# Turning the quantized rows by DMA within SBUF instead of on TensorE

## The chip, the cores and the metric

The kernel runs on all 8 cores of one Trainium2 chip. Every core holds 16 of the 128 sequences and works on them alone, without exchange. The metric is the device time in microseconds of the slowest core. Engines are named as in the profile: PE (TensorE), DVE (VectorE), ACT (ScalarE), POOL (GpSimd) and SP, the engine on whose queue this kernel issues all its DMAs.

## What is computed

```python
h = tok(x, conv_w, conv_b, ln1_g, ln1_b, ln2_g, ln2_b)   # x (128, 250, 256) -> h (128, 125, 256): conv of
                                                         # pairs of steps, layernorm, skip, gelu, layernorm
h = h + attn(_layernorm(h), qk, ov)                      # causal attention within a sequence of 125 rows
h = h + ffn(_layernorm(h), w_gate, w_up, w_down)

def _weight_quant(w):
    scale = 1.0 / jnp.clip(jnp.mean(jnp.abs(w)), 1e-05)
    return jnp.clip(jnp.round(w * scale), -1.0, 1.0) / scale
def _act_quant(x):
    scale = 127.0 / jnp.clip(jnp.max(jnp.abs(x), axis=-1, keepdims=True), 1e-05)
    return jnp.clip(jnp.round(x * scale), -128.0, 127.0) / scale
def ffn(x, w_gate, w_up, w_down):                        # inner width 1024
    gate = silu(act_quant(x) @ weight_quant(w_gate).T)
    up = act_quant(x) @ weight_quant(w_up).T
    return act_quant(gate * up) @ weight_quant(w_down).T
```

The change lies in the last line: `u` = gate * up is quantized per row and multiplied by the third ternary weight.

## The kernel before

Rows of a sequence (125) lie on partitions, channels on columns. The 16 sequences go in 8 pairs (p) through the convolution, the norms and attention, and one by one (i) through the feed-forward part. Every step has a name and a number, such as `u_round:3`. What sets the order is written out by hand: four tables at the top of the file (`TENSOR_ORDER`, `VECTOR_ORDER`, `SCALAR_ORDER`, `GPSIMD_ORDER`) list the steps of PE, DVE, ACT and POOL, one after the other, and every engine runs its table in order. A step on another engine is waited for by a semaphore (`done(stage, n)`), so an engine that waits holds all that stands behind. SP issues the loads in a fixed order and then, in a loop over the pairs, waits for `add_ffn` and stores the output rows.

The feed-forward part of one sequence runs like this. `q_round` rounds the normed rows, `turn_q` (PE) turns them, `copy_qT` (ACT or DVE) copies them out of PSUM. `make_gate` and `make_up` (PE, L1016) write `gate_ps` and `up_ps`, of which there is one each, so `make_gate:i+1` waits for `silu:i` and `make_up:i+1` for `times_up:i`. `silu` (ACT, L580) writes `u`, a ring of four buffers of 125 x 1024 f32. On DVE `times_up` (L838) multiplies `up_ps` in, `u_max` (L843) takes the largest magnitude of each row, and `u_top`, `u_inv` work on single columns. On POOL `u_scale` (L429) and `u_round` (L446) follow: `u_round` multiplies by the scale and adds a constant (`ROUNDER`), so that the lower half of each f32 word holds the rounded value as 16 bits. Sequence 15 has `u_scale` and `u_round` on DVE (L869).

Then `turn_u` (PE, L1037) transposes the eight 125 x 128 blocks of those halves into a PSUM bank, and `copy_uT` takes the constant off and writes `uT`, bf16, two buffers: on ACT (L587) for 11 sequences, on DVE (L876) for sequences 0, 2, 3, 4 and 15. `down` (PE, L1046) is eight matmuls of `uT` with the third weight, and `ffn_scale` with `add_ffn`, or `add_ffn` on DVE alone (L882), scale the result and add it to the rows. The PSUM banks that are not `gate_ps` or `up_ps` are a ring of four (`ring`) that the steps of PE take in turn.

Other names that occur below: `hT_hi` (ACT or DVE) and `hT_lo` (POOL, L414) split the turned rows of a pair for attention, `stats_3`, `moments_a` and `shift_a` are parts of layernorms, `q_scale` (L823) is the scale for `q_round`, `add_att` adds the attention's result, `neg_max` and `mask_scores` belong to the softmax. `w_raw` are the f32 weights as loaded, 2048 columns for each of three matrices; `weight_round` (DVE) is their last reader.

## Time and profile before

| | before |
|---|---|
| median of 2 runs | 168.85 us (168.43 to 169.27) |
| the profiled execution | 169.92 us, its slowest core's span 168.1 us |
| busy in the span | PE 141.1, DVE 134.4, POOL 125.1, ACT 111.8 us |
| HBM read, written | 13.04 MB, 2.05 MB |

One execution is profiled, on its slowest core; times count from the first instruction of its span. The page gives the busy time of each engine over the whole span and in 40 slices. In the first third the input loads set the pace. From about 100 us on the feed-forward part of one sequence runs beside the attention of later pairs, and from about 140 us alone. The sums of the whole span mix these stages, so the rows below are read by stretch.

### The profile page before, as it was taken

The page shows a single profiled execution, that of the slowest core. Times are in us where ns is not written, and L with a number is a line of the kernel's source. Part 1 is how long each engine was busy: PE and PEld are TensorE (multiplying, and loading weights), DVE is VectorE, ACT ScalarE, POOL GpSimd, SP SyncE. Part 2 cuts the span into 40 slices and gives each one's busy share as a digit, 9 for nine tenths or more (in the row PEclk, how much of TensorE's full clock was granted, in tenths as well). Part 3 has the DMA queues.
Part 4 walks back from the last instruction along what each step waited for, and adds up shares of the span by engine and source line. Part 5 has one row for each costly group of instructions (what it writes and reads, how often), then busy time and mean ns, then how long its engine had stood idle before and what let it go on. Part 6 is the DMA issues. An engine that isn't in the chain of part 4 may idle for free.

```text
span 168.1 us, 3140 instructions; the slowest of 8 cores (165.2 to 168.1 us)
## 1 busy us (share of the span) xinstructions
PE 141.1 (84%) x910; PEld 116.5 (69%) x910; DVE 134.4 (80%) x368; ACT 111.8 (66%) x220; POOL 125.1 (74%) x215
## 2 busy tenths in 40 slices
PE   6739967399366996794999699999999999999991
PEld 6528856378254885693989468888887666777881
DVE  0020899529977799879968999999999999999971
ACT  3000010736589697595879869999997969897770
POOL 4001695475998988999889997788865977999850
PEclk9996999879955799999599999999999999999999
DMA  4979999999995000000000000000001020012114
GB/s 105 177 196 286 242 246 260 236 324 407 262 229 127 16 2 0 6 0 0 0 0 4 0 0 0 8 0 0 4 16 47 0 61 6 21 39 65 61 34 151
DMA packets 5370, 15.28 MB, mean 91 GB/s; under 512 B 797, under 2 KB 1431, under 8 KB 4970
## 3 DMA queue, kind: packets, MB, share of 16 engines
q1 hardware_dynamic: 5354, 15.09, 34.4%
q8 instruction: 7, 0.11, 0.3%
q14 instruction: 9, 0.07, 0.1%
HBM read 13.04 MB, written 2.05 MB: 90 GB/s over the span
## 4 chain that ended last, share of the span: by engine, by line
PE 45%; DMA 14%; POOL 10%; DVE 9%; SPq 9%; issue 8%; ACT 3%; DVEq 0%; ACTq 0%; POOLq 0%
DMA x_sb<-in_x_rows 14%; PE ring L951 10%; PE ring L1046 7%; PE up_ps L1016 6%; PE gate_ps L1016 6%; PE ring L981 5%; SPq L323 4%; PE ring L1037 4%; POOL rstd L372 3%; PE ring L931 3%; SPq L315 2%; POOL attn_lo L406 2%; PE ring L998 2%; SPq L302 1%; DVE u_max L843 1%
## 5 line engine op out<-in xcount | busy, mean ns | idle before, releaser
L931 PE MATMUL ring<-conv_sb,xT 128*125 128x256 f32 x128 | 37.4, 446 | 8.0 <-issue 5.2
L931 PEld LDWEIGHTS ring<-conv_sb,xT 128*125 128x125 f32 x128 | 27.3, 224 | 14.1 <-issue 5.7
L384 POOL TENSOR_TENSOR x_sb<-x_sb 125x512 f32<-125x512 f32 x8 | 11.0, 1375 | 21.9 <-DMA x_sb<-in_x_rows 21.9
L372 POOL TENSOR_TENSOR rstd<-var_eps,neg_half 125x2 f32<-125x2 f32 x24 | 18.8, 788 | 1.1 <-DVE var_eps L685 0.4
L838 DVE TENSOR_TENSOR u<-u,up_ps 125x1024 f32<-125x1024 f32 x16 | 19.3, 1208 | 0.0
L843 DVE TENSOR_REDUCE u_max<-u 125x1 f32<-125x1024 f32 x16 | 19.3, 1203 | 0.1
L580 ACT ACTIVATE u<-gate_ps,step_gate 125x1024 f32<-125x1024 f32 x16 | 17.8, 1115 | 1.6 <-PE gate_ps L1016 1.6
L446 POOL TENSOR_SCALAR u<-u,u_scale 125x1024 f32<-125x1024 f32 x15 | 17.1, 1142 | 0.4
L1016 PE MATMUL up_ps<-w_tern,qT 128*125 128x512 bf16 x64 | 16.5, 380 | 0.4 <-issue 0.4
L1046 PE MATMUL ring<-w_tern,uT 128*125 128x256 bf16 x128 | 16.6, 273 | 0.1
L1016 PE MATMUL gate_ps<-w_tern,qT 128*125 128x512 bf16 x64 | 16.5, 380 | 0.0
L1046 PEld LDWEIGHTS ring<-w_tern,uT 128*125 128x125 bf16 x128 | 14.2, 137 | 1.6 <-issue 0.6
L481 ACT ACTIVATE rows<-rows 125x512 f32<-125x512 f32 x3 | 1.9, 630 | 19.8 <-DVE rows L732 19.8
L440 POOL TENSOR_SCALAR n<-n,q_scale 125x256 f32<-125x256 f32 x16 | 9.7, 614 | 4.3 <-DVE q_scale L823 3.9
L951 PE MATMUL ring<-hT_hi,attn_lo 128*128 128x250 f32 x32 | 7.4, 315 | 6.5 <-POOL attn_lo L406 2.8
L981 PE MATMUL ring<-hT,aT 128*125 128x125 f32 x64 | 9.5, 295 | 2.6 <-ACT aT L537 2.6
L587 ACT ACTIVATE uT<-ring 128x1000 bf16<-128x1000 int16 x11 | 10.8, 1008 | 0.8 <-PE ring L1037 0.3
L951 PEld LDWEIGHTS ring<-hT_hi,attn_lo 128*128 128x128 f32 x32 | 5.2, 198 | 8.3 <-issue 4.9
L981 PEld LDWEIGHTS ring<-hT,aT 128*125 128x125 f32 x64 | 8.5, 206 | 3.5 <-ACT aT L537 3.1
L732 DVE SCALAR_TENSOR_TENSOR rows<-rows,rstd,x_sb 125x256 f32<-125x256 f32 x16 | 10.1, 645 | 0.9 <-POOL rstd L372 0.6
L1016 PEld LDWEIGHTS up_ps<-w_tern,qT 128*125 128x125 bf16 x64 | 8.0, 137 | 3.9 <-issue 0.8
L1037 PEld LDWEIGHTS ring<-ident_b,u 125*128 125x128 bf16 x128 | 8.1, 98 | 3.7 <-issue 1.7
(133 smaller groups left out, 409.8 us busy)
## 6 DMA issues: line engine op xcount, KB each, us to landing
x_sb<-in_x_rows SPq DMA_DIRECT2D x8, 448.0 KB
xT<-in_x_turned SPq DMA_DIRECT2D x7, 500.0 KB, 18.0
out_rows<-rows SPq DMA_DIRECT2D x7, 224.0 KB
...
```

The costliest lines, as they stand in the source:

```text
L372: pool.tensor_tensor(rstd[k][0:T, pair(p)], var_eps[k][0:T, pair(p)], neg_half[0:T, :], ALU.pow).then_inc(signal(f"rstd_{k}", p), 1)
L384: pool.tensor_tensor(x_sb[0:T, pair(p), 0:C], x_sb[0:T, pair(p), 0:C], x_sb[0:T, pair(p), C:2 * C], ALU.add).then_inc(signal("skip_sum", p ...
L446: pool.tensor_scalar(values, values, u_scale[0:T, i:i + 1], ROUNDER, ALU.mult, ALU.add).then_inc(signal("u_round", i), 1)
L580: act.activation(u[0:T, i % UBUFS, :], gate_ps[0:T, :], ACT.Silu, scale=step_gate[0:T, i:i + 1]).then_inc(signal("silu", i), 1)
L838: dve.tensor_tensor(u[0:T, i % UBUFS, :], u[0:T, i % UBUFS, :], up_ps[0:T, :], ALU.mult).then_inc(signal("times_up", i), 1)
L843: dve.tensor_reduce(u_max[0:T, i:i + 1], u[0:T, i % UBUFS, :], AX_X, ALU.max, apply_absolute_value=True).then_inc(signal("u_max", i), 1)
L931: pe.matmul(dst, xT[:, PAIR * p + n, j, :], conv_sb[:, j, :], start=(j == 0), stop=False)
L951: last = pe.matmul(dst, lhsT_of(lhsT, d), rhs_of(rhs, d), start=(k == 0 and d == 0), stop=(k == len(passes) - 1 and d == CC - 1))
L981: last = pe.matmul(dst[0:T, n * T:(n + 1) * T], aT[:, p % 2, e, n * T:(n + 1) * T], hT[:, p % 2, e, n * T:(n + 1) * T], start=(e == 0), st ...
L1016: last = pe.matmul(dst[0:T, hh * FH:(hh + 1) * FH], qT[:, (i // PAIR) % 2, c * PAIR + i % PAIR, 0:T], wT[:, c, hh * FH:(hh + 1) * FH], sta ...
L1037: last = pe.transpose(bf16_bank(dst, FC)[:, j, 0:T], rounded(u[0:T, i % UBUFS, j * P:(j + 1) * P]), ident_b[0:T, 0:T])
L1046: last = pe.matmul(dst[0:T, 0:C], uT[:, i % 2, j, 0:T], wdT[:, j, :], start=(j == 0), stop=(j == FC - 1))
```

## The change

`u_round` no longer adds the constant: it writes `u` times its scale into a 16 bit integer buffer `u_int` (four buffers, in the space of `w_raw` 0, whose last reader it waits for once). For each sequence SP issues a transposing DMA (`dma_start_transpose`), 128 x 1024 elements of two bytes, from `u_int` to `u_turned` (two buffers in the space of `w_raw` 1), and raises `turned_u0` or `turned_u1` when it has landed. `copy_uT`, now on DVE for all 16 sequences, converts `u_turned` to bf16 in `uT` (same space). `turn_u` on PE and the 11 `copy_uT` on ACT are gone; `down` reads `uT` as before. `silu` waits for `u_round` of the buffer's last use in place of `turn_u`. On SP the store of a pair stands behind the turn of a sequence five to six places later; the last three stores stand behind all turns. In the four tables nothing else has moved: without `turn_u` and `copy_uT` each table lists the same steps in the same order.

The diff without the tables, of which it lists every line anew because of the line breaks; one of the moved entries of DVE's table as a sample:

```diff
-    u_top:9 u_inv:9 u_max:10 shift_3:7 times_up:11 q_max:7 u_top:10 q_top:7 q_inv:7 q_scale:7 u_inv:10 u_max:11
...
+    stats_3:15 u_inv:8 moments_3:7 u_max:9 times_up:10 u_top:9 u_inv:9 u_max:10 copy_uT:8 shift_3:7 times_up:11
+    q_max:7 copy_uT:9 u_top:10 q_top:7 q_inv:7 q_scale:7 u_inv:10 u_max:11 times_up:12 u_top:11 u_inv:11 u_max:12
...
@@ -134,7 +134,6 @@
     "turn_p": lambda p: ("copy_pT", p),
     "make_pv": lambda p: ("att_scale" if ("att_scale", PAIR * p + 1) in ENGINE_OF else "add_att", PAIR * p + 1),
     "turn_q": lambda p: ("copy_qT", p),
-    "turn_u": lambda i: ("copy_uT", i),
     "down": lambda i: ("ffn_scale" if ("ffn_scale", i) in ENGINE_OF else "add_ffn", i),
 }
 RING = 4
@@ -216,7 +215,9 @@
         qT = sb("qT", [P, 2, CC * PAIR, TS], BF16)
         UBUFS = 4
         u = sb("u", [P, UBUFS, F])
-        uT = sb("uT", [P, 2, FC, TS], BF16)
+        u_int = w_raw[0][:, :].bitcast(I16).rearrange("p (n f) -> p n f", n=UBUFS)
+        u_turned = w_raw[1][:, 0:F].bitcast(I16).rearrange("p (n j t) -> p n j t", n=2, j=FC)
+        uT = w_raw[1][:, F:2 * F].bitcast(BF16).rearrange("p (n j t) -> p n j t", n=2, j=FC)
         ffn = sb("ffn", [P, 2, C])
 
 
@@ -237,6 +238,7 @@
         ones_filled = sem("ones_filled")
         filled = sem("filled")
         stored = sem("stored")
+        turned_u = [sem(f"turned_u{k}") for k in range(2)]
         finished = {(stage, name): sem(f"{stage}_on_{name}")
                     for stage, name in sorted({(stage, name) for (stage, _), name in ENGINE_OF.items()})}
 
@@ -326,12 +328,26 @@
             for name in LOADS:
                 load(name)
 
-            for p in range(PAIRS):
-                for part in ([pair(p)] if p < PAIRS - 1 else [slice(i, i + 1) for i in range(PAIR * p, NSEQ)]):
-                    for i in range(part.start, part.stop):
-                        sp.wait_ge(*done("add_ffn", i))
-                    for r0, r1 in ROWS:
-                        sp.dma_start(out[r0:r1, part, :], rows[r0:r1, part, :]).then_inc(stored, 16)
+            def turn_u(i):
+                sp.wait_ge(*done("u_round", i))
+                if i == 0:
+                    sp.wait_ge(*done("weight_round", 1))
+                if i >= 2:
+                    sp.wait_ge(*done("copy_uT", i - 2))
+                sp.dma_start_transpose(u_turned[:, i % 2, :, :], u_int[:, i % UBUFS, :]).then_inc(turned_u[i % 2], 16)
+
+            def store(i0, i1):
+                for i in range(i0, i1):
+                    sp.wait_ge(*done("add_ffn", i))
+                for r0, r1 in ROWS:
+                    sp.dma_start(out[r0:r1, i0:i1, :], rows[r0:r1, i0:i1, :]).then_inc(stored, 16)
+
+            for i in range(NSEQ):
+                turn_u(i)
+                if i >= 5 and i % 2:
+                    store(i - 5, i - 3)
+            for i0, i1 in ((12, 14), (14, 15), (15, 16)):
+                store(i0, i1)
             sp.wait_ge(stored, 16 * len(ROWS) * (PAIRS - 1 + PAIR))
 
         @block.gpsimd
@@ -442,9 +458,12 @@
 
             def u_round(i):
                 pool.wait_ge(*done("u_scale", i))
-                values = u[0:T, i % UBUFS, :]
-                pool.tensor_scalar(values, values, u_scale[0:T, i:i + 1], ROUNDER,
-                                   ALU.mult, ALU.add).then_inc(signal("u_round", i), 1)
+                if i == 0:
+                    pool.wait_ge(*done("weight_round", 0))
+                if i >= UBUFS:
+                    pool.wait_ge(*done("copy_uT", i - UBUFS))
+                pool.tensor_scalar(u_int[0:T, i % UBUFS, :], u[0:T, i % UBUFS, :], u_scale[0:T, i:i + 1], None,
+                                   ALU.mult).then_inc(signal("u_round", i), 1)
 
             def down_step(i):
                 pool.wait_ge(*done("u_top", i))
@@ -576,16 +595,9 @@
                 act.wait_ge(*done("make_gate", i))
                 act.wait_ge(*done("q_steps", i // PAIR))
                 if i >= UBUFS:
-                    act.wait_ge(*done("turn_u", i - UBUFS))
+                    act.wait_ge(*done("u_round", i - UBUFS))
                 act.activation(u[0:T, i % UBUFS, :], gate_ps[0:T, :], ACT.Silu,
                                scale=step_gate[0:T, i:i + 1]).then_inc(signal("silu", i), 1)
-
-            def copy_uT(i):
-                act.wait_ge(*done("turn_u", i))
-                if i >= 2:
-                    act.wait_ge(*done("down", i - 2))
-                act.activation(uT[:, i % 2, :, 0:T], int_bank(bank_of["turn_u", i], FC)[:, :, 0:T], ACT.Copy,
-                               bias=-float(ROUNDED_AS)).then_inc(signal("copy_uT", i), 1)
 
             def ffn_scale(i):
                 act.wait_ge(*done("down", i))
@@ -599,7 +611,7 @@
             steps = {"weight_abs": weight_abs, "gelu": gelu, "gelu_sum": gelu_sum, "square_2": square_2,
                      "norm_2": norm_2, "norm_a": norm_a, "norm_3": norm_3, "copy_hT": copy_hT, "copy_aT": copy_aT,
                      "copy_v": copy_v, "exp": exp, "copy_pT": copy_pT, "att_scale": att_scale, "copy_qT": copy_qT,
-                     "silu": silu, "copy_uT": copy_uT, "ffn_scale": ffn_scale, "attn_hi": attn_hi_of,
+                     "silu": silu, "ffn_scale": ffn_scale, "attn_hi": attn_hi_of,
                      "hT_hi": turned_hi}
             for stage, n in ORDERS["scalar"]:
                 steps[stage](n)
@@ -865,16 +877,16 @@
 
             def u_round(i):
                 dve.wait_ge(*done("u_scale", i))
-                values = u[0:T, i % UBUFS, :]
-                dve.tensor_scalar(values, values, u_scale[0:T, i:i + 1], ROUNDER, ALU.mult,
-                                  ALU.add).then_inc(signal("u_round", i), 1)
+                if i >= UBUFS:
+                    dve.wait_ge(*done("copy_uT", i - UBUFS))
+                dve.tensor_scalar(u_int[0:T, i % UBUFS, :], u[0:T, i % UBUFS, :], u_scale[0:T, i:i + 1], None,
+                                  ALU.mult).then_inc(signal("u_round", i), 1)
 
             def copy_uT(i):
-                dve.wait_ge(*done("turn_u", i))
+                dve.wait_ge(turned_u[i % 2], 16 * (i // 2 + 1))
                 if i >= 2:
                     dve.wait_ge(*done("down", i - 2))
-                dve.tensor_scalar(uT[:, i % 2, :, 0:T], int_bank(bank_of["turn_u", i], FC)[:, :, 0:T],
-                                  -float(ROUNDED_AS), None, ALU.add).then_inc(signal("copy_uT", i), 1)
+                dve.tensor_copy(uT[:, i % 2, :, :], u_turned[:, i % 2, :, :]).then_inc(signal("copy_uT", i), 1)
 
             def add_ffn(i):
                 dve.wait_ge(*done("down", i))
@@ -1030,14 +1042,6 @@
                     pe.wait_ge(*done("times_up", i - 1))
                 inner("make_up", i, wuT, up_ps)
 
-            def turn_u(i):
-                pe.wait_ge(*done("u_round", i))
-                dst = take_bank("turn_u", i)
-                for j in range(FC):
-                    last = pe.transpose(bf16_bank(dst, FC)[:, j, 0:T],
-                                        rounded(u[0:T, i % UBUFS, j * P:(j + 1) * P]), ident_b[0:T, 0:T])
-                last.then_inc(signal("turn_u", i), 1)
-
             def down(i):
                 pe.wait_ge(*done("weight_ternary", 2))
                 pe.wait_ge(*done("copy_uT", i))
@@ -1049,7 +1053,7 @@
 
             steps = {"weight_total": weight_total, "conv": conv, "turn_h": turn_h, "make_aT": make_aT,
                      "make_v": make_v, "make_scores": make_scores, "turn_p": turn_p, "make_pv": make_pv,
-                     "turn_q": turn_q, "make_gate": make_gate, "make_up": make_up, "turn_u": turn_u, "down": down}
+                     "turn_q": turn_q, "make_gate": make_gate, "make_up": make_up, "down": down}
 
 
             pe.wait_ge(ones_filled, 1)
```

What stands in a row on DVE where the first two copies are, before (`times_up:2` to `moments_3:3`; `uT<-ring` is `copy_uT:0`):

```order
L838 TENSOR_TENSOR u<-u,up_ps 125x1024
L792 TENSOR_SCALAR neg_max<-s_max 125x2
L797 RECIPROCAL p_inv<-p_sum 125x2
L665 BN_STATS stats<-rows 125x6
L769 CAST hT_hi<-hT 128x500
L665 BN_STATS stats<-rows 125x6
L876 TENSOR_SCALAR uT<-ring 128x8x125
L831 TENSOR_SCALAR qT<-ring 128x4x125
L669 BN_AGGR mv<-stats 125x2
```

And in the change, where `w_raw<-w_raw` is `copy_uT`, first of sequence 0, then of sequence 1:

```order
L850 TENSOR_TENSOR u<-u,up_ps 125x1024
L889 CAST w_raw<-w_raw 128x1024
L804 TENSOR_SCALAR neg_max<-s_max 125x2
L809 RECIPROCAL p_inv<-p_sum 125x2
L677 BN_STATS stats<-rows 125x6
L781 CAST hT_hi<-hT 128x500
L677 BN_STATS stats<-rows 125x6
L889 CAST w_raw<-w_raw 128x1024
L843 TENSOR_SCALAR qT<-ring 128x4x125
L681 BN_AGGR mv<-stats 125x2
```

The copy of sequence 0 has moved ahead by four steps, and in its old place, ahead of `copy_qT:2`, stands the copy of sequence 1, which ACT had before.

A late place on DVE, before, from `u_max:10` to `u_max:11`:

```order
L843 TENSOR_REDUCE u_max<-u 125x1
L698 SCALAR_TENSOR_TENSOR shift<-mv,rstd 125x2
L838 TENSOR_TENSOR u<-u,up_ps 125x1024
L809 TENSOR_REDUCE q_max<-n 125x2
L849 TENSOR_SCALAR u_top<-u_max,step_up 125x1
L814 TENSOR_SCALAR q_top<-q_max 125x2
L819 RECIPROCAL q_inv<-q_top 125x2
L823 TENSOR_SCALAR q_scale<-q_inv 125x2
L854 RECIPROCAL u_inv<-u_top 125x1
L843 TENSOR_REDUCE u_max<-u 125x1
```

The same stretch of DVE in the change, with the copies of sequences 8 and 9:

```order
L855 TENSOR_REDUCE u_max<-u 125x1
L889 CAST w_raw<-w_raw 128x1024
L710 SCALAR_TENSOR_TENSOR shift<-mv,rstd 125x2
L850 TENSOR_TENSOR u<-u,up_ps 125x1024
L821 TENSOR_REDUCE q_max<-n 125x2
L889 CAST w_raw<-w_raw 128x1024
L861 TENSOR_SCALAR u_top<-u_max,step_up 125x1
L826 TENSOR_SCALAR q_top<-q_max 125x2
L831 RECIPROCAL q_inv<-q_top 125x2
L835 TENSOR_SCALAR q_scale<-q_inv 125x2
L866 RECIPROCAL u_inv<-u_top 125x1
L855 TENSOR_REDUCE u_max<-u 125x1
```

Two copies stand here that ACT did before; all else is in its old order.

## Rows read from the trace of the kernel before

**Rows 1.** The page: busy time by engine, then GB/s in 40 slices.
```profile
PE 141.1 (84%) x910; PEld 116.5 (69%) x910; DVE 134.4 (80%) x368; ACT 111.8 (66%) x220; POOL 125.1 (74%) x215
...
GB/s 105 177 196 286 242 246 260 236 324 407 262 229 127 16 2 0 6 0 0 0 0 4 0 0 0 8 0 0 4 16 47 0 61 6 21 39 65 61 34 151
```
**Rows 2.** Windows: stretch, length; busy PE, PEld, DVE, ACT, POOL; PE clock, DMA, GB/s.
```profile
100.00:160.00 60.00, 58.77 (x459) 46.70 (x458) 59.31 (x148) 54.30 (x92) 49.80 (x103) 1.00 0.08 23
```
**Rows 3.** Chain that ended last: start, length, what; one of the turns.
```profile
155.03 0.44 PE ring L1037 x8
```
**Rows 4.** Groups by line: shapes and count; busy us, mean ns; idle before.
```profile
L587 ACT ACTIVATE uT<-ring 128x1000 bf16<-128x1000 int16 x11 | 10.8, 1008 | 0.8 <-PE ring L1037 0.3 <-PE ring L1046 0.2 <-issue 0.2
...
L644 DVE TENSOR_SCALAR w_tern<-w_int 128x2048 bf16<-128x2048 int8 x3 | 3.6, 1213 | 0.0
...
L876 DVE TENSOR_SCALAR uT<-ring 128x1000 bf16<-128x1000 int16 x5 | 3.4, 678 | 0.6 <-PE ring L1037 0.6
```
**Rows 5.** Line L769: duration ns min/median/max, first and last start.
```profile
L769 DVE CAST hT_hi<-hT x4: 398/412/1274, 67.0 to 106.0; 128x500 fp32r<-128x500 f32 x4
```
**Rows 6.** Lines L299 (256 KB loads), L318 (250 KB loads), L334 (stores).
```profile
DMA to landing us min/median/max: 2.7/3.8/4.9
...
DMA to landing us min/median/max: 4.0/4.6/5.2
...
L334 SPq DMA_DIRECT2D out_rows<-rows x18: 316/378/902, 125.0 to 166.0; - x18
```
**Rows 7.** Waits of SP's queue: us in total, times, longest; the last stores.
```profile
SPq L160 <- DMA out_rows<-rows: 1.3, 1, 1.3
```
**Rows 8.** Timeline of DVE: start us, us, what; at the places of copies.
```profile
105.24 0.42 DVE L792 TENSOR_SCALAR neg_max<-s_max 125x2 f32<-125x2 f32 x1
...
105.96 0.40 DVE L769 CAST hT_hi<-hT 128x500 fp32r<-128x500 f32 x1
106.27 0.41 DVE L665 BATCH_NORM_STATS2 stats<-rows 125x6 f32<-125x256 f32 x1
106.61 0.66 DVE L876 TENSOR_SCALAR uT<-ring 128x1000 bf16<-128x1000 int16 x1
...
113.40 0.67 DVE L809 TENSOR_REDUCE q_max<-n 125x2 f32<-125x512 f32 x1
...
114.80 0.17 DVE L823 TENSOR_SCALAR q_scale<-q_inv 125x2 f32<-125x2 f32 x1
...
119.03 0.68 DVE L876 TENSOR_SCALAR uT<-ring 128x1000 bf16<-128x1000 int16 x1
...
148.34 0.17 DVE L823 TENSOR_SCALAR q_scale<-q_inv 125x2 f32<-125x2 f32 x1
...
152.17 1.21 DVE L838 TENSOR_TENSOR u<-u,up_ps 125x1024 f32<-125x1024 f32 x1
```
**Rows 9.** Timeline of POOL: rounding of sequences 0 to 3 and 10, hT_lo.
```profile
101.87 1.13 POOL L446 TENSOR_SCALAR u<-u,u_scale 125x1024 f32<-125x1024 f32 x1
...
106.44 1.24 POOL L414 TENSOR_TENSOR hT_lo<-hT,hT_hi 128x500 fp32r<-128x500 f32 x1 [0.81 <-DVE hT_hi L769]
107.66 1.13 POOL L446 TENSOR_SCALAR u<-u,u_scale 125x1024 f32<-125x1024 f32 x1
...
113.37 1.12 POOL L446 TENSOR_SCALAR u<-u,u_scale 125x1024 f32<-125x1024 f32 x1
...
118.30 1.26 POOL L414 TENSOR_TENSOR hT_lo<-hT,hT_hi 128x500 fp32r<-128x500 f32 x1 [1.02 <-ACT hT_hi L531]
...
120.91 1.13 POOL L446 TENSOR_SCALAR u<-u,u_scale 125x1024 f32<-125x1024 f32 x1
...
150.12 1.14 POOL L446 TENSOR_SCALAR u<-u,u_scale 125x1024 f32<-125x1024 f32 x1
```
**Rows 10.** Timeline of PE: an idle time, and make_gate of sequence 4.
```profile
79.87 0.47 PE L951 MATMUL ring<-hT_hi,attn_lo 128*128 128x250 f32 x2 [2.14 <-issue]
...
110.13 1.03 PE L1016 MATMUL gate_ps<-w_tern,qT 128*125 128x512 bf16 x4
```
**Rows 11.** Windows, columns as in rows 2, behind that idle time of PE.
```profile
80.00:84.00 4.00, 4.00 (x22) 4.00 (x23) 4.00 (x16) 3.49 (x10) 3.68 (x5) 0.57 0.00 0
```

More of the change, by code:

```diff
@@ L63 @@
-    q_scale:1 weight_ternary:2 stats_a:12 times_up:0 stats_a:13 u_max:0 moments_a:6 u_top:0 shift_3:2 times_up:1
-    u_inv:0 mask_scores:8 shift_a:6 mask_scores:9 add_att:6 add_att:7 q_max:2 u_max:1 q_top:2 mask_scores:10 q_inv:2
-    u_top:1 neg_max:4 q_scale:2 u_inv:1 mask_scores:11 times_up:2 neg_max:5 inv_sum:4 stats_3:6 hT_hi:6 stats_3:7
-    copy_uT:0 copy_qT:2 moments_3:3 stats_a:14 u_max:2 stats_a:15 times_up:3 u_top:2 shift_3:3 moments_a:7 u_inv:2
-    stats_3:8 inv_sum:5 u_max:3 shift_a:7 stats_3:9 q_max:3 u_top:3 q_top:3 u_inv:3 moments_3:4 q_inv:3 q_scale:3
@@ L73 @@
-    q_top:6 u_top:8 times_up:9 q_inv:6 stats_3:14 q_scale:6 stats_3:15 u_inv:8 moments_3:7 u_max:9 times_up:10
-    u_top:9 u_inv:9 u_max:10 shift_3:7 times_up:11 q_max:7 u_top:10 q_top:7 q_inv:7 q_scale:7 u_inv:10 u_max:11
-    times_up:12 u_top:11 u_inv:11 u_max:12 times_up:13 u_top:12 u_inv:12 u_max:13 u_top:13 u_inv:13 times_up:14
-    u_max:14 u_top:14 u_inv:14 times_up:15 u_max:15 u_top:15 u_inv:15 u_scale:15 u_round:15 add_ffn:12 copy_uT:15
-    add_ffn:14 add_ffn:15
+    bias_parts:0 bias_rest:0 double_ln1:0 stats_1:0 stats_1:1 moments_1:0 scale_1:0 scale_1:1 add_skip:0
@@ new lines @@
+    add_skip:14 hT_hi:2 weight_round:2 add_skip:15 add_att:0 add_att:1 stats_3:0 stats_3:1 stats_2:12
+    mask_scores:2 mask_scores:3 moments_3:0 neg_max:1 weight_round:1 stats_a:8 stats_a:9 stats_2:13 moments_a:4
+    hT_hi:3 moments_2:6 shift_3:0 weight_round:0 mask_scores:4 shift_a:4 mask_scores:5 var_eps_2:6 h_shift:5
+    inv_sum:1 q_max:0 neg_max:2 stats_a:10 stats_a:11 q_top:0 shift_2:6 moments_a:5 q_inv:0 stats_3:2 q_scale:0
+    weight_ternary:0 hT_hi:4 stats_3:3 copy_qT:0 inv_sum:2 mask_scores:6 shift_a:5 moments_3:1 mask_scores:7
@@ new lines @@
+    add_att:4 neg_max:3 weight_ternary:1 norm_3:2 norm_3:3 add_att:5 q_max:1 stats_3:4 q_top:1 stats_3:5 inv_sum:3
+    q_inv:1 moments_3:2 q_scale:1 weight_ternary:2 stats_a:12 times_up:0 stats_a:13 u_max:0 moments_a:6 u_top:0
+    shift_3:2 times_up:1 u_inv:0 mask_scores:8 shift_a:6 mask_scores:9 add_att:6 add_att:7 q_max:2 u_max:1 q_top:2
+    mask_scores:10 q_inv:2 u_top:1 neg_max:4 q_scale:2 u_inv:1 mask_scores:11 times_up:2 copy_uT:0 neg_max:5
+    inv_sum:4 stats_3:6 hT_hi:6 stats_3:7 copy_uT:1 copy_qT:2 moments_3:3 stats_a:14 u_max:2 stats_a:15 times_up:3
@@ new lines @@
+    u_top:2 shift_3:3 moments_a:7 u_inv:2 stats_3:8 inv_sum:5 u_max:3 shift_a:7 stats_3:9 copy_uT:2 q_max:3
+    u_top:3 q_top:3 u_inv:3 moments_3:4 q_inv:3 q_scale:3 times_up:4 mask_scores:12 u_max:4 shift_3:4 down_step:2
+    u_top:4 mask_scores:13 u_inv:4 times_up:5 copy_uT:3 u_max:5 stats_3:10 neg_max:6 q_max:4 stats_3:11 q_top:4
+    moments_3:5 times_up:6 u_top:5 q_inv:4 add_ffn:1 norm_3:10 q_scale:4 norm_3:11 mask_scores:14 mask_scores:15
+    down_step:5 neg_max:7 q_max:5 u_inv:5 q_top:5 q_inv:5 q_scale:5 inv_sum:6 u_max:6 copy_uT:4 times_up:7 u_top:6
@@ L78 @@
+    u_top:14 u_inv:14 times_up:15 copy_uT:13 u_max:15 u_top:15 u_inv:15 u_scale:15 u_round:15 copy_uT:14
+    add_ffn:12 copy_uT:15 add_ffn:14 add_ffn:15
 """
@@ L90 @@
[L90 to L94 removed]
+    norm_2:3 copy_hT:0 gelu_sum:6 gelu_sum:7 hT_hi:0 square_2:6 square_2:7 weight_abs:0 norm_2:6 copy_aT:0
```

85 lines of the change are left out of this document (37 added, 48 removed).

## Prediction

> **What bounds the kernel now.** I read the page's busy shares first: over the whole span PE is the busiest engine [rows 1], but that mixes an input-bound first half with the rest. So I cut out the stretch in which the change acts, 100 to 160 us. There PE is busy 58.77 of 60 us and DVE 59.31, at a granted clock of 1.00, while ACT and POOL have more room [rows 2]. The reader should see two engines without idle time, each running a fixed order. Then I read the chain that ended last: from 140 us on it runs through PE, and each turn of u stands in it with 0.44 us [rows 3]. One would conclude that taking work from PE helps. But DVE is as full as PE, and what DVE waits for is lost to both: PE's `make_gate` needs DVE's `copy_qT`, its `make_up` DVE's `times_up`. So the question is what the change does to DVE's order.
>
> **What it removes.** On PE 16 `turn_u` of eight transposes, 16 x 0.44 = 7.0 us of chain time [rows 3]. On ACT 11 copies out of PSUM, 10.8 us [rows 4]; ACT was not full, so I count them as nothing. The rounding stays one instruction of the same shape on the same engine (15 on POOL, 1.13 us each, [rows 9]) and I count no change; its output is narrower, and DVE does not run it but for sequence 15.
>
> **What it adds on DVE.** 16 copies from SBUF instead of 5 from PSUM. No row has an integer 16 bit copy from SBUF. The nearest is the integer to bf16 pass over SBUF: 1.21 us for 2048 columns, 0.6 for 1024 [rows 4]. Bounds: 0.3, half of it, for a source of two bytes read faster than these rows show; 1.3 where it meets POOL, as a conversion in SBUF of 0.40 us once took 1.27 [rows 5]. I take 0.6. The old five cost 0.68 [rows 4]. The copies of the first 15 sequences then add 15 x 0.6 - 4 x 0.68 = 6.3 us, and old and new copy of sequence 15 cancel.
>
> **What it adds between rounding and copy.** Before, the way was eight transposes on PE, 0.6 us. Now it is a transfer of 256 KB on SP's queue; call L the time from the end of `u_round` to landing. No transposing transfer is in the trace. Loads of the same bytes at the very start, with little beside them, land 2.7 us after their issue, and 5.2 us as the fourth of four [rows 6]. Lower bound: the last, tiny stores are issued from 166.0 at the latest, 0.38 us each [rows 6], and waited for 1.3 us more [rows 7], so some 1.7 us; with semaphore and more bytes I use 2.1. I take the lone load, 2.7, and add 0.6 because the turned transfer writes 256 byte pieces and may move its bytes at half the rate (256 KB at the 407 GB/s of the page's fastest slice take 0.64 us, [rows 1]): L = 3.3, range 2.1 to 5.2. SP itself has room: nothing but stores stands there, and each store is placed behind a turn that comes two and a half pairs later. Its wait for the copy two sequences earlier is met before the rounding ends, since that copy stands ahead of the `u_inv` on which the rounding rests.
>
> The Trainium skill, page "VectorE: DVE Perf Modes", section "The three transpose paths", speaks against the change: 1309 ns for one 128 x 128 block by DMA against 390 ns by TensorE. Eight such in a row would be an estimated 10.5 us in place of the 0.64 of the bytes, L near 12.5, and the sum below would come to some +132 us. No row here shows such a block by DMA. By the page "Advanced Engine Details and Errata", section "X-Bar Transpose (TRN2)", transposing transfers are as fast as plain ones: L = 2.7, and the sum +29.
>
> **Where DVE then waits.** DVE stands still at a copy until its data is there, and everything behind stands too. For each copy I take its place in DVE's order (start of the row that follows) and the end of `u_round` (start on POOL plus 1.13) [rows 8, 9], and ask what of the way between them starts behind the last wait.
>
> Copy 0 stands at 105.24; rounding 0 ends at 103.00: a wait of L - 2.2 = 1.1.
>
> Copy 1 is the clearest. Three steps after copy 0 DVE runs `hT_hi` 6 (105.96), one `stats_3` (106.27), and then the copy (106.61). On POOL `hT_lo` 6 (106.44) waits for that `hT_hi`, and `u_round` 1 (107.66) stands behind it. So the data cannot come before 108.8 + L, whatever else is late: DVE waits L + 2.2 = 5.5 us. Right behind it is `copy_qT` 2, for which PE's `make_gate` (110.13 before, [rows 10]) waits in turn. The cover that hid the turn before, PE doing it while DVE worked on, is gone.
>
> Copy 2 stands at 113.40; `u_round` 2 starts at 113.37 behind a POOL chain that begins with a moment of DVE after copy 1, so both shift alike: L + 1.1 = 4.4.
>
> Copy 3 stands at 119.03; its rounding ends at 122.04, of which 1.02 was a wait for ACT that now has time to vanish (118.30). POOL's part begins with `q_scale` 3 (114.80), behind copy 2: L + 2.0 = 5.3.
>
> The other twelve go by the same reading: 0 where the rounding starts ahead of an earlier wait (copies 4, 6, 11, 14), and for 5, 7, 8, 9, 10, 12, 13, 15: 2.2, 1.3, 2.3, 0.8, 2.4, 0.6, 0.6, 2.3 us, together 12.5. One as a sample: copy 10 stands at 152.17; its rounding (150.12) needs `q_scale` 7 (148.34), which follows copy 9; it ends at 151.25, so L - 0.9 = 2.4.
>
> Sum of waits: 1.1 + 5.5 + 4.4 + 5.3 + 12.5 = 28.8; with the copies 35.1 us. PE's 7.0 us come back nowhere, as PE waits for DVE. DVE has only 0.69 us of idle time in the stretch [rows 2] to absorb them. About ten of the waits hold L once, so a microsecond of L is worth some 10.5 us. The profiled execution took 169.9 us, of which the span is 168.1; with 35.1 it would be 205.0, and from the median of the runs, 168.85, it is 203.95. I forecast 204. With L = 2.1 and a copy of 0.3 the same sum is 18.6, so 187; with L = 5.2 it is 55.6, so 224.
>
> **Rivals.** *The clock.* After PE's idle time of 2.14 us before 79.87 [rows 10] the granted clock was 0.57 on the mean from 80 to 84 us, most of it at the lower level of 1.2 GHz, though PE was busy throughout [rows 11]; that is 4 x 0.43 = 1.7 us lost. Three waits here are twice as long, four about as long. Against it: PE waits for DVE, so some of the loss is hidden. Three falls that count give 204 + 5 = 209, seven 216. Chance 0.19.
>
> *A short transfer.* Turning costs nothing: L between 2.1 and 2.7, 187 to 198. For it speaks the lone load; against it the small pieces. Chance 0.21. The page on errata above is for this one.
>
> *The turn goes piece by piece.* If the queue handles each of the eight blocks like a DMA of its own, with 0.38 us of issue each [rows 6], seven more are 2.7, L = 6.0, and the sum 35.1 + 2.7 x 10.5 = 63: 232 us, more if transfers queue behind each other. Nothing in the trace speaks for or against. Chance 0.13. The page on the three transpose paths is for this one, and would go further.
>
> *PE's gain wins.* If the turned data landed before DVE reached each copy, PE's 7.0 us would count: 168.9 - 7.0 = 162 where the 6.3 us of copies find room on DVE, 168 where they don't. This decides at the place of copy 1: it needs L + 2.2 below zero there, or idle time on DVE later to make up the wait, and [rows 2] shows none. Chance 0.04 for the first and 0.03 for the second.
>
> **How the numbers follow.** The forecast itself (L from 2.7 to 4.2, 198 to 214) has 0.40. The range 187 to 229 takes in the forecast, the short transfer, the clock on top of L = 5.2 (224 + 5), and leaves out the piecewise turn and the gain: 0.80 is held. Slower by over 2% (about what a measurement of this kernel can tell from no change) is all but the last rival: 0.93; same 0.03; faster 0.04.
>
> **What would show it.** In the changed kernel's profile: the turns' time from issue to landing (L, 3.3); copies of about 0.6 us, whose idle time before them is the largest on DVE and ends with the turned tile; a wait near 5.5 us before the second of them, and PE idle ahead of `make_gate` 4 at the same time; DVE's busy time in the last 60 us well under 90%. Wrong would be the forecast if those waits were under 1 us, or if DVE waited but ACT and PE, not the turn, ended it; the sum would be off by 10.5 us for each microsecond by which L is.

## The result and the profile after

The changed kernel takes 221.84 us (median of 11 runs, 220.3 to 223.93), the kernel before 169.03 us on the same chip (10 runs): 1.312 times as long, 95% interval 1.306 to 1.318. That is 52.8 us more; the forecast was 204 us, 35 us more, in a range of 187 to 229. In most executions of the experiments below some cores ran the kernel before at a granted clock near 0.82 and in 173 to 177 us, so its median there is up to 178, and spans are compared with those of its other, undisturbed cores (a clock above 0.89), 165 to 170 us.

The page of the changed kernel, busy time by engine, then the chain that ended last by engine and by line (to set beside [rows 1]):

```profile
PE 154.9 (70%) x782; PEld 123.6 (56%) x782; DVE 141.1 (64%) x379; ACT 103.2 (46%) x209; POOL 151.2 (68%) x215
...
PE 24%; POOL 23%; issue 19%; DMA 15%; DVE 10%; SPq 6%; ACT 0%; DVEq 0%; POOLq 0%; ACTq 0%
DMA x_sb<-in_x_rows 9%; POOL w_raw L465 8%; DMA w_raw<-w_raw 6%; PE ring L1050 6%; PE ring L963 5%; PE up_ps L1028 4%; POOL rstd L388 3%; PE gate_ps L1028 3%; PE ring L1010 3%; SPq L325 2%; POOL n L456 2%; DVE rows L744 1%; POOL rstda L388 1%; DVE stats L677 1%; PE ring L993 1%
```

No engine is full any more. The chain changes engine all the time, and the two lines in it that are new are the rounding on POOL (L465) and the turn (`w_raw<-w_raw`). The windows of the changed kernel, columns as in [rows 2]:

```profile
100.00:160.00 60.00, 39.27 (x215) 30.97 (x215) 31.79 (x99) 32.22 (x59) 35.12 (x51) 0.80 0.15 23
160.00:200.00 40.00, 24.66 (x103) 16.63 (x102) 22.53 (x45) 13.04 (x20) 30.20 (x43) 0.78 0.31 61
200.00:222.00 22.00, 12.05 (x56) 9.14 (x54) 11.43 (x20) 2.53 (x4) 12.04 (x13) 0.66 0.50 115
```

DVE works 31.79 of 60 us where it worked 59.31 [rows 2]. Its waits (us in total, times, longest) say for what it stood:

```profile
DVE w_raw L889 <- DMA w_raw<-w_raw: 46.5, 13, 8.1
...
DVE w_raw L889 <- PE ring L1050: 4.7, 2, 2.6
```

`w_raw L889` is `copy_uT`: 46.5 us for the turned data, and 4.7 us for `down`, which has to leave `uT`. Together 51.2 us. DVE's busy time grew by 6.7 us as well and its other idle time fell by 3.9, which makes up the 54.0 by which this core's span is longer than the one profiled before. Now the parts of the way, three groups by line of the changed kernel: the copy on DVE, the rounding on POOL, the turn on SP's queue (duration in ns, min/median/max, first and last start).

```profile
L889 DVE CAST w_raw<-w_raw x16: 426/427/1283, 108.0 to 216.8; 128x1024 bf16<-128x1024 int16 x16
```
```profile
L465 POOL TENSOR_SCALAR w_raw<-u,u_scale x15: 2841/2843/3062, 100.6 to 208.8; 125x1024 int16<-125x1024 f32 x15
```
```profile
L337 SPq DMA_TRANSPOSE w_raw<-w_raw x16: 1232/1233/2250, 103.5 to 213.7; - x16
...
DMA to landing us min/median/max: 3.0/3.1/4.8
```

The surprise is the middle one: 2.84 us for the rounding, 1.13 before [rows 9]. The place of copy 1 shows all of them at work, first DVE, then POOL, of the changed kernel (start, us; in brackets the idle time before and what ended it):

```profile
108.82 0.41 DVE L781 CAST hT_hi<-hT 128x500 fp32r<-128x500 f32 x1
109.14 0.42 DVE L677 BATCH_NORM_STATS2 stats<-rows 125x6 f32<-125x256 f32 x1
116.49 0.43 DVE L889 CAST w_raw<-w_raw 128x1024 bf16<-128x1024 int16 x1 [6.93 <-DMA w_raw<-w_raw]
116.83 0.42 DVE L843 TENSOR_SCALAR qT<-ring 128x500 bf16<-128x500 int16 x1
```
```profile
109.31 1.24 POOL L430 TENSOR_TENSOR hT_lo<-hT,hT_hi 128x500 fp32r<-128x500 f32 x1 [4.05 <-DVE hT_hi L781]
110.52 2.84 POOL L465 TENSOR_SCALAR w_raw<-u,u_scale 125x1024 int16<-125x1024 f32 x1
```

POOL's `hT_lo` waits for DVE's `hT_hi`, the rounding stands behind it and ends at 113.36, and 3.1 us later the copy runs. DVE has stood for 6.93 us. PE follows in its own timeline. `down` 0 needs a buffer of the ring that DVE's `copy_qT` 2 empties, and that step stands behind copy 1; `make_gate` 4 comes at 119.12 instead of 110.13 [rows 10], and takes 1.87 us instead of 1.03 (the granted clock is 0.61 there):

```profile
117.39 1.94 PE L1050 MATMUL ring<-w_tern,w_raw 128*125 128x256 bf16 x8 [3.85 <-DVE qT L843]
119.12 1.87 PE L1028 MATMUL gate_ps<-w_tern,qT 128*125 128x512 bf16 x4
```

### The profile page after: what moved, and what is told of

It reads as the page before. It is cut to its first block, busy times and chain, and to the rows that moved or that the text cites. A ratio compares the mean times of both kernels' runs of the same rounds, so it can differ in the third digit from the quotient of the medians.

```text
span 222.1 us, 2912 instructions; the slowest of 8 cores (216.8 to 222.1 us)
## 1 busy us (share of the span) xinstructions
PE 154.9 (70%) x782; PEld 123.6 (56%) x782; DVE 141.1 (64%) x379; ACT 103.2 (46%) x209; POOL 151.2 (68%) x215
## 2 busy tenths in 40 slices
DMA packets 22265, 19.46 MB, mean 88 GB/s; under 512 B 17693, under 2 KB 18327, under 8 KB 21866
## 4 chain that ended last, share of the span: by engine, by line
PE 24%; POOL 23%; issue 19%; DMA 15%; DVE 10%; SPq 6%; ACT 0%; DVEq 0%; POOLq 0%; ACTq 0%
DMA x_sb<-in_x_rows 9%; POOL w_raw L465 8%; DMA w_raw<-w_raw 6%; PE ring L1050 6%; PE ring L963 5%; PE up_ps L1028 4%; POOL rstd L388 3%; PE gate_ps L1028 3%; PE ring L1010 3%; SPq L325 2%; POOL n L456 2%; DVE rows L744 1%; POOL rstda L388 1%; DVE stats L677 1%; PE ring L993 1%
## 5 line engine op out<-in xcount | busy, mean ns | idle before, releaser
L465 POOL TENSOR_SCALAR w_raw<-u,u_scale 125x1024 int16<-125x1024 f32 x15 | 42.9, 2862 | 0.4
L889 DVE CAST w_raw<-w_raw 128x1024 bf16<-128x1024 int16 x16 | 9.2, 576 | 51.1 <-DMA w_raw<-w_raw 46.5
L1028 PE MATMUL up_ps<-w_tern,qT 128*125 128x512 bf16 x64 | 20.6, 453 | 16.4 <-issue 16.4
L1050 PE MATMUL ring<-w_tern,w_raw 128*125 128x256 bf16 x128 | 24.1, 357 | 8.8 <-issue 4.9
L1050 PEld LDWEIGHTS ring<-w_tern,w_raw 128*125 128x125 bf16 x128 | 21.8, 189 | 11.8 <-issue 11.4
L400 POOL TENSOR_TENSOR x_sb<-x_sb 125x512 f32<-125x512 f32 x8 | 10.5, 1307 | 20.5 <-DMA x_sb<-in_x_rows 20.5
L1028 PE MATMUL gate_ps<-w_tern,qT 128*125 128x512 bf16 x64 | 21.3, 467 | 0.0
L1028 PEld LDWEIGHTS gate_ps<-w_tern,qT 128*125 128x125 bf16 x64 | 10.2, 164 | 6.1 <-issue 3.4
L608 ACT ACTIVATE ffn<-ring,step_down 125x256 f32<-125x256 f32 x11 | 5.2, 471 | 17.5 <-PE ring L1050 14.0
L383 POOL TENSOR_TENSOR var_eps<-mv,eps 125x2 f32<-125x2 f32 x15 | 4.8, 322 | 11.6 <-DVE mv L682 11.6
L517 ACT ACTIVATE n<-rows,shift,rstd 125x256 f32<-125x256 f32 x12 | 6.6, 593 | 12.6 <-DVE shift L710 12.6
L430 POOL TENSOR_TENSOR hT_lo<-hT,hT_hi 128x500 fp32r<-128x500 f32 x7 | 9.2, 1313 | 4.6 <-DVE hT_hi L781 4.0
```

The lines of the kernel that those rows point to most:

```text
L400: pool.tensor_tensor(x_sb[0:T, pair(p), 0:C], x_sb[0:T, pair(p), 0:C], x_sb[0:T, pair(p), C:2 * C], ALU.add).then_inc(signal("skip_sum", p ...
L430: pool.tensor_tensor(hT_lo[:, p % 2, :, :], hT[:, p % 2, :, :], hT_hi[:, p % 2, :, :].bitcast(F32), ALU.subtract).then_inc(signal("hT_lo", ...
L465: pool.tensor_scalar(u_int[0:T, i % UBUFS, :], u[0:T, i % UBUFS, :], u_scale[0:T, i:i + 1], None, ALU.mult).then_inc(signal("u_round", i), 1)
L1028: last = pe.matmul(dst[0:T, hh * FH:(hh + 1) * FH], qT[:, (i // PAIR) % 2, c * PAIR + i % PAIR, 0:T], wT[:, c, hh * FH:(hh + 1) * FH], sta ...
L1050: last = pe.matmul(dst[0:T, 0:C], uT[:, i % 2, j, 0:T], wdT[:, j, :], start=(j == 0), stop=(j == FC - 1))
```

## The experiments

Spans are those of the profiled execution, of all cores where nothing else is said. The experiments ran on three chips (the first four, the next four and the last three on one each), between which the kernel before differs by 0.8 us on the mean.

**Is it the copies' place in DVE's order?** All waits are kept, and copies 0 to 13 stand later in DVE's table. Two places of many, cut at `...`; the first shows too that the change had moved copy 0 ahead by five steps, `neg_max` to `stats_3`, not by four:

```diff
-    times_up:2 copy_uT:0 neg_max:5 inv_sum:4 stats_3:6 hT_hi:6 stats_3:7 copy_uT:1 copy_qT:2 moments_3:3 stats_a:14
+    times_up:2 neg_max:5 inv_sum:4 stats_3:6 hT_hi:6 stats_3:7 copy_qT:2 moments_3:3 stats_a:14 copy_uT:0
...
+    times_up:5 u_max:5 copy_uT:1 stats_3:10
```

> The changed kernel with one edit: copy_uT of sequences 0 to 13 stands later in DVE's table, just ahead of the time at which PE began down of that sequence in the kernel before. Theory 1 (the cost is the place in DVE's order: DVE stands at a copy while the turned tile is still on its way): the 46.5 us for which DVE waited for the tile fall below 12 us; what is left is POOL, whose rounding takes 2.84 us instead of 1.13 and which then has some 24 us more work in a stretch with 10 us of idle time: 183 to 195 us. Rival (the turned transfers hold the kernel up wherever the copy stands): above 210 us, with the waits moved to PE.

Measured: 190.87 us, spans 187.2 to 188.8 on all cores. The waits of DVE on core 1, and its stretch from 100 to 160 us:

```profile
DVE w_raw L889 <- DMA w_raw<-w_raw: 7.9, 6, 2.6
```
```profile
100.00:160.00 60.00, 47.64 (x285) 35.13 (x284) 51.92 (x135) 41.49 (x75) 56.73 (x85) 0.94 0.26 52
```

The same work in another order gives back 31 us, and of 46.5 us of waits 7.9 are left (9.8 on the slowest core). The fullest engine is now POOL, 56.73 of 60 us, with the long rounding.

**What makes the rounding long?** First, the kernel before with a rounding that writes int16, turned by TensorE as before; of the edit, the rounding:

```diff
-                pool.tensor_scalar(values, values, u_scale[0:T, i:i + 1], ROUNDER,
+                pool.tensor_scalar(u_int[0:T, i % UBUFS, :], values, u_scale[0:T, i:i + 1], float(ROUNDED_AS),
...
```

> The kernel before with one part of the change: u_round writes its result as 16 bit integers (with the same constant 0x4300 added) into a buffer of its own, and TensorE turns these. No turned transfer, copies as before. Theory 2 (the slow rounding on POOL is a cost of its own): POOL's rounding takes 2.8 us, 15 x 1.7 = 25 us more work on an engine with about 10 us of idle time from 100 to 160 us: 180 to 190 us. Rival (POOL is off the path, only the wait for the tile counts): 169 to 173 us.

Measured: 178.44 us against 178.32, ratio 1.00 (0.98 to 1.03); undisturbed cores span 165.4 to 166.9. The group of the rounding:

```profile
L452 POOL TENSOR_SCALAR w_raw<-u,u_scale x15: 1115/1118/1137, 102.1 to 165.7; 125x1024 int16<-125x1024 f32 x15
```

My expectation missed: writing int16 is not what is slow. Two differences are left, the single operation (`mult, None` in the change) and the sign of the values.

**What is the long rounding worth?** Two ways to shorten it in the changed kernel. One rounds in f32 in place, with the constant; the turn then moves a buffer that is never written, so the result leaves out the rounded values.

```diff
-                pool.tensor_scalar(u_int[0:T, i % UBUFS, :], u[0:T, i % UBUFS, :], u_scale[0:T, i:i + 1], None,
-                                   ALU.mult).then_inc(signal("u_round", i), 1)
+                pool.tensor_scalar(u[0:T, i % UBUFS, :], u[0:T, i % UBUFS, :], u_scale[0:T, i:i + 1], ROUNDER,
+                                   ALU.mult, ALU.add).then_inc(signal("u_round", i), 1)
```

> The changed kernel, but u_round writes f32 in place with the constant as in the kernel before; the integer buffer that is turned is never written (the rounded values are left out of the result), all transfers, waits and copies stand. Theory (the forecast missed only POOL's 1.7 us per rounding, which lie in front of about ten waits, 10.5 x 1.7 = 18 us): 199 to 206 us, and POOL's rounding back at 1.13 us. Rival (the rest over the forecast of 204 us came from the lower clock of TensorE or from the waits of copies for down): above 213 us.

Measured: 200.99 us, spans 196.2 to 198.2. The rounding took 1.12 us, and DVE's waits for the turn are 29.3 us in place of 46.5. The mean granted clock was 0.77 on two cores and 0.86 to 0.89 on the others, yet the spans agree within 1%.

The other puts `u_round` 0 to 14 on ACT (1.15 us each):

```diff
+                act.activation(u_int[0:T, i % UBUFS, :], u[0:T, i % UBUFS, :], ACT.Copy,
+                               scale=u_scale[0:T, i:i + 1]).then_inc(signal("u_round", i), 1)
```

> The changed kernel with u_round of sequences 0 to 14 on ACT (scale and conversion to 16 bit integers in one activation), at places in ACT's table near those at which POOL rounded before. Theory (the slow 16 bit write is POOL's own): ACT's rounding takes 1.0 to 1.2 us, as silu of the same shape, and the time is 196 to 208 us. Rival (writing f32 as 16 bit integers is slow on every engine): about 2 us or more on ACT, and above 210 us.

Measured: 208.52 us, spans 203.0 to 206.0, between what the two theories gave (up to 208, above 210). ACT writes the int16 in 1.15 us, but in its fixed order the rounding itself now stands and waits, and ACT's later steps with it:

```profile
ACT w_raw L607 <- POOL u_scale L444: 19.5, 7, 5.3
```

**Form or values?** The changed kernel with an addition of zero, nothing else:

```diff
-                pool.tensor_scalar(u_int[0:T, i % UBUFS, :], u[0:T, i % UBUFS, :], u_scale[0:T, i:i + 1], None,
-                                   ALU.mult).then_inc(signal("u_round", i), 1)
+                pool.tensor_scalar(u_int[0:T, i % UBUFS, :], u[0:T, i % UBUFS, :], u_scale[0:T, i:i + 1], 0.0,
+                                   ALU.mult, ALU.add).then_inc(signal("u_round", i), 1)
```

> The changed kernel, with one edit: POOL's rounding is a multiplication and an addition of 0.0 (two operations of one instruction) in place of the multiplication alone. The same values are written as int16. In the changed kernel's trace the rounding took 2.84 us on POOL; in the run that wrote int16 by a multiplication and an addition of 0x4300 it took 1.12 us. Theory A, the form with one operation is what is slow: the rounding falls to 1.12 us and the time to 199 to 206 us, about what the run with f32 rounding gave (1.7 us less at each of the waits of VectorE, about 20 us in all). Theory B, the values are what is slow (here they are negative as well as positive, there all were positive): the rounding stays at 2.8 us and the time at 219 to 224 us.

Measured: 201.2 us, 1.184 times the kernel before (1.175 to 1.194), spans 197.1 to 201.1. The rounding, then DVE's waits:

```profile
L465 POOL TENSOR_SCALAR w_raw<-u,u_scale x15: 1115/1118/1136, 101.1 to 188.6; 125x1024 int16<-125x1024 f32 x15
```
```profile
DVE w_raw L889 <- DMA w_raw<-w_raw: 29.5, 11, 6.6
```

The same values, written as the same type, take 1.12 us with two operations and 2.84 with one. That is 20.6 of the 52.8 us. The price is POOL's own: DVE rounds sequence 15, still with one operation, in 0.75 us here, and took 0.75 us with two in the kernel before.

**Both at once.** The two operations and the later copies together (both edits as above):

> The changed kernel with two edits: the rounding with two operations, and VectorE's copies 0 to 13 later in its order, as in the run that moved them alone (190.9 us). If the place in VectorE's order and the length of the rounding are together all of the loss: VectorE waits for the transfers under 8 us in all, POOL is no longer at 57 of 60 us in the stage from 100 to 160, and the time is 168 to 176 us, within 4% of the kernel before. If something else is lost too (the turn's transfer in the memory, the descriptors, SP's queue): 180 to 188 us. If the rounding stays at 2.8 us: 188 to 192 us.

Measured: 177.18 us, ratio 1.042 (1.032 to 1.051), just above the 168 to 176 of the first reading; spans 173.2 to 174.7, about 7 us above the undisturbed kernel before. DVE waits 3.1 us for the turn and is busy 59.45 of 60 us:

```profile
100.00:160.00 60.00, 53.88 (x337) 38.95 (x334) 59.45 (x152) 46.25 (x83) 49.30 (x100) 1.00 0.35 71
```

Order and rounding are most of the loss. The 7 us that are left lie in two places. From the first `u_max` to the last, DVE takes 65.7 us (96.5 to 162.2 on this core) in place of 62.7, which the added copies on a full engine can account for (16 of 0.58 less five old ones of 0.68, 5.8 us in all). From the start of the last `u_max` to the end it is 12.5 us in place of 8.8: there the last turns have no other work to lie under, and DVE stands 2.19 us at copy 14.

**What does turning in the transfer cost?** The version with two operations, with a plain transfer of the same bytes; the turn is left out.

```diff
-                sp.dma_start_transpose(u_turned[:, i % 2, :, :], u_int[:, i % UBUFS, :]).then_inc(turned_u[i % 2], 16)
+                sp.dma_start(u_turned[:, i % 2, :, :].rearrange("p j t -> p (j t)"), u_int[:, i % UBUFS, :]).then_inc(turned_u[i % 2], 16)
```

> The kernel with two operations in the rounding, and a plain transfer of the same 256 KB within SBUF in place of the transposing one; the turn itself is left out, so the output is not the reference's. The order and all waits are the same. If a turn by DMA is as fast as a plain transfer: landing 3.0 to 3.1 us, issue about the same, and the time within 2% of the kernel with two operations that turns. If the turn costs time of its own: landing 2.0 to 2.5 us (the shortest plain loads of the kernel before landed in 2.7 us, from outside SBUF), an issue shorter than 1.23 us, and 6 to 11 us less in all (10.5 us for each us of landing).

Measured: 195.85 us, spans 190.0 to 194.1. The transfer's group, first with the turn (two operations), then plain:

```profile
L337 SPq DMA_TRANSPOSE w_raw<-w_raw x16: 1216/1218/2584, 102.3 to 192.5; - x16
...
DMA to landing us min/median/max: 3.1/3.1/4.5
```
```profile
L337 SPq DMA_DIRECT2D w_raw<-w_raw x16: 464/471/526, 103.0 to 186.5; - x16
...
DMA to landing us min/median/max: 2.3/2.3/3.9
```

Turning adds 0.75 us to the issue and 0.8 to the landing, which counts from the start of the issue: 5.4 us here, just under the 6 to 11 expected, or 6.7 us per us of landing.

**A version without the copies.** The rounding writes u times scale plus 1536 as fp16, where whole numbers of this size are exact; the turned data goes straight into `uT`, four buffers; a ninth matmul of `down` takes 1536 times the column sums of the weight off again.

```diff
-                pool.tensor_scalar(u_int[0:T, i % UBUFS, :], u[0:T, i % UBUFS, :], u_scale[0:T, i:i + 1], None,
-                                   ALU.mult).then_inc(signal("u_round", i), 1)
+                pool.tensor_scalar(u_half[0:T, i % UBUFS, :], u[0:T, i % UBUFS, :], u_scale[0:T, i:i + 1],
+                                   HALF_ROUNDER, ALU.mult, ALU.add).then_inc(signal("u_round", i), 1)
...
+                pe.matmul(dst[0:T, 0:C], minus_half[:, 0:T], w_sum[:, 0:C], start=True, stop=False)
+                pe.wait_ge(turned_u[i % UBUFS], 16 * (i // UBUFS + 1))
```

> A version without the copies: u times its scale plus 1536 is written as fp16 (a whole number from 1409 to 1663, exact in fp16), the transposing transfer puts it straight into one of four uT buffers, the matmul of down takes it from there, and one more matmul of each tile adds -1536 times the column sums of the third weight (three additions on VectorE, once). TensorE waits for the transfer, VectorE never does. Theory (the loss is VectorE standing at its copies): no wait of VectorE for these transfers, TensorE has 8 turns a tile less and one matmul more, ScalarE and VectorE no copies out of PSUM, and since in the kernel before the matmuls of down come 4 to 13 us behind the rounding but for the last tiles (1.9 to 4 us), the transfer's 3.1 us and its issue lie under other work: 162 to 169 us, at or below the kernel before. Rival (a wait of TensorE takes the place of VectorE's): 16 waits of 1 to 2 us on TensorE, 180 to 195 us.

Measured: 178.35 us, ratio 1.049 (1.042 to 1.055); undisturbed cores span 171.8 to 173.5, above the 162 to 169 of the theory and below the rival's 180. DVE has no wait for the turn, and PE few (core 0, whole span; 1.3 us on core 4):

```profile
PE ring L1060 <- DMA w_raw<-w_raw: 3.6, 3, 2.6
```

So PE's waits did not take the place of DVE's 46.5 us, but I had missed the size: the column sums (2.4 us) and a clearing of unused rows (1.8 us) put 4.2 us on DVE in place of the copies. The next version makes the sums by eight matmuls of PE and a copy on ACT, and drops the clearing:

```diff
+                    last = pe.matmul(dst[:, 0:C], ones_half[:, :], wdT[:, j, :], start=(j == 0), stop=(j == FC - 1))
...
+                act.copy(w_sum[:, :], bank_of["sum_wd", 0][:, 0:C]).then_inc(signal("copy_wsum", 0), 1)
```

> The version without copies (fp16, offset 1536), with less on VectorE: the column sums of the third weight are made once by eight matmuls of TensorE and one copy on ScalarE in place of three additions of VectorE (2.4 us), and the transfers move the bits as int16, so the clearing of the three unused rows (1.8 us on VectorE) is gone. In the stage from 100 us to 160 us of the version before it VectorE was busy for 58 of 60 us. If VectorE's work is what bounds that version, 4.2 us come off it: 172 us of an undisturbed core becomes 167 to 169 us, within 1.5% of the kernel before. If the waits of TensorE for the transfers bound it (3.4 us seen there): no change, 171 to 173 us.

Measured: 175.58 us, ratio 1.024 (0.996 to 1.051), which does not tell it apart from the kernel before; spans 167.5 to 172.8, six of the eight above 171, where the second reading of the expectation put them. Over all its runs the undisturbed cores take 170.3 us on the mean, against 171.7 for the version before it and 166.8 for the kernel before. PE and DVE both have a few us of room in its stage (core 0):

```profile
100.00:160.00 60.00, 56.00 (x373) 43.51 (x372) 57.15 (x144) 45.99 (x82) 49.65 (x104) 1.00 0.46 84
```

The 3.5 us are not lost in this stage, nor ahead of it. DVE's group of `u_max` (first and last start) shows it, in the kernel before and then in this version (core 1):

```profile
L843 DVE TENSOR_REDUCE u_max<-u x16: 1185/1200/1221, 96.6 to 159.3; 125x1 f32<-125x1024 f32 x16
```
```profile
L868 DVE TENSOR_REDUCE u_max<-u x16: 1184/1202/1221, 97.2 to 159.3; 125x1 f32<-125x1024 f32 x16
```

From the first to the last it is 62.1 us in place of 62.7 (62.0 to 62.2 on all cores), so there the freed work is worth some half a microsecond. From the start of the last to the end of the span it is 13.5 us in place of 8.8 (10.6 to 14.2 over the cores). The last two turns have no other work to lie under and land late here, 5.0 and 4.5 us after their issue; PE stands before `down` 14 and then runs it in 1.69 us in place of 1.04, at a lower clock (core 1):

```profile
166.19 1.69 PE L1067 MATMUL ring<-w_tern,w_raw 128*125 128x256 f16 x8 [3.53 <-DMA w_raw<-w_raw]
```

It is the best version with a turn by DMA that I found, and none beat the kernel before. A version that leaves the last sequences to TensorE was not run. Moving four normalizations from DVE to ACT as well:

```diff
-    ... norm_3:10 q_scale:4 norm_3:11
+    ... shift_3:5 q_scale:4
```

> The run before it with four normalizations (2, 3, 10 and 11; 0.78 us each) moved from VectorE to ScalarE, which has 13 of 60 us free there, and two shifts (0.35 us each) added on VectorE: 2.4 us less of VectorE, 2.4 us more of ScalarE. If VectorE's work bounds it: 1.5 to 2.5 us less than the run before it, 164 to 167 us, 0 to 2% below the kernel before. If ScalarE's order now makes others wait: no change or 1 to 3 us more.

Measured: 181.6 us, 1.066 (1.045 to 1.087). DVE's `q_max` now waits for ACT's norms (core 0, 80 to 140 us). The second reading of the expectation held, and by more than the 1 to 3 us that it said: undisturbed cores take 174.6 us on the mean, 4.3 more than without this step:

```profile
DVE q_max L834 <- ACT n L526: 7.1, 4, 5.0
```

Last, the kernel before without an edit, on the chip of the last two versions:

> The kernel before, unchanged, on the same chip as the two versions in fp16, for its stages: in the first 40 us the loads may land later on one chip than on another (in the runs of the version in fp16 VectorE had 12.7 to 15.3 us of work done between 20 and 40 us, in the kernel before 16.9 to 17.3 us). If that is the chip: the kernel before shows the same 13 to 15 us here. If it is the kernel in fp16: 17 us.

Measured: one run, 178.95 us, undisturbed cores spanning 165.6 to 169.8. From 20 to 40 us DVE was busy 17.15 us on core 6, and 13.14 and 11.96 us on cores 0 and 7, which end some 4 us later than core 6: the loads of the start differ by that much from core to core without any change. So a late start of a core of the versions in fp16 says nothing against them.

## Why the forecast was right and where it was wrong

**The mechanism was right.** DVE stands at most copies for rounding and transfer, and PE's freed time does not make up for it. That follows from the late copies (31 us back with the same work) and from copy 1, whose place, causes and effect on `make_gate` 4 are the ones forecast.

**The step that failed** is "The rounding stays one instruction of the same shape on the same engine ... and I count no change". Shape, engine and count did stay; the time did not: 2.84 us in place of 1.13. By the forecast's own slope of 10.5 us for each us between rounding and copy, the missing 1.7 us are worth 18 us: 204 + 18 = 222, and 221.84 was measured. The diff had shown it: `ROUNDER, ALU.mult, ALU.add` became `None, ALU.mult`, and I looked at the output's width only. With two operations the kernel takes 201.2 us, close to the forecast, and DVE's waits for the turn are 29.5 us, where the sum had 28.8. That the result lies in the range is luck: its upper part stood there for a landing of up to 5.2 us and for the clock, not for the rounding. That 222 is met so closely is in part chance too, as the terms below miss in both directions.

**The other terms.** L was 3.1 us for 3.3; the value for the lone load, 2.7, lies between the 2.3 of a plain transfer within SBUF and this. The copy took 0.43 us at the median and 0.58 on the mean, for 0.6. With 1.7 us of rounding more and 0.2 of L less, single waits can be set beside the trace; the last column is the run with two operations:

| copy | forecast | with both corrected | measured | two operations |
|---|---|---|---|---|
| 0 | 1.1 | 2.6 | 3.95 | 2.17 |
| 1 | 5.5 | 7.0 | 6.93 | 5.23 |
| 2 | 4.4 | 5.9 | 5.87 | 4.15 |
| 3 | 5.3 | 6.8 | 8.05 | 6.57 |
| 8 | 2.3 | 3.8 | 3.68 | 2.91 |
| 10 | 2.4 | 3.9 | 3.85 | 2.12 |

The run with two operations is the cleaner test, as only L is off there: with 0.2 less for it, twelve of the sixteen waits are within 0.4 us of the forecast. The other four say what it had wrong. Copies 0 and 8 waited some 1 us longer because their turns landed late there, after 4.5 and 4.0 us in place of 3.1. Copy 3 waited 1.5 us longer because the forecast let POOL's wait for ACT ahead of rounding 3 vanish; POOL still waited for ACT there, twice, 0.59 and 1.37 us. Copy 12 waited 2.60 us for `down`, not for the turn.

In the changed kernel the waits of two copies for `down` come to 4.7 us, none of it forecast. Each stands for a `down` behind PE steps that an earlier copy held up and that ran at the lower clock: before copy 7, `make_up`, `make_gate` and `down` took 1.9 us each, in place of some 1.03. Of the copies that I had at zero, all four waited there, 0.75 to 2.73 us; the longest is copy 4, whose turn landed after 4.8 us. And copy 13, with 0.6 in the forecast, did not wait.

The slope came out at 20.6 / 1.72 = 12 us per us for the rounding, and at 6.7 for the transfer: 10.5 lies between, and it is no constant, as waits near zero come in or drop out. (The forecast's own list has twelve waits above zero where it counts about ten; and with 10.5 its two outer sums come to some 18 and 55, not 18.6 and 55.6, which leaves 187 and 224 as they are.)

**The rivals.** The clock did fall, to 0.80, 0.78 and 0.66 in the three windows. In the run with f32 rounding cores at 0.77 and at 0.89 ended together, so that much of the mean clock cost next to nothing while DVE is waited for; but the waits for `down` above end at PE steps of the lower clock, so a few us may be its. No run of the changed kernel had the full clock, and its share is not shown. The turn piece by piece falls: one transfer lands in 3.1 us, and the forecast for it was 6.0. The short transfer is out by the same 3.1 us, as it needed 2.7 or less. With the piecewise turn falls what the Trainium skill, page "VectorE: DVE Perf Modes", section "The three transpose paths", would have made of it by the forecast's estimate, an L near 12.5. The Trainium skill, page "Advanced Engine Details and Errata", section "X-Bar Transpose (TRN2)", has transposing transfers as fast as plain ones; here they land in 3.1 against 2.3 us, so the measurement decides against it by 0.8 us, though the truth is much nearer to it than to the other. That PE's gain wins fell as forecast. Where next to nothing waits (the second version in fp16), the gain in the stage is half a microsecond, as DVE has nearly as much to do there as before, and the last two turns cost more than that.

What stays open: why one operation is slower than two on POOL, and whether it is so for f32 output, as only int16 was run; and what the lower clock itself costs the changed kernel.
